# Identity products in TensorE's waits and a final sum shared with TensorE in a four-layer fp32 kernel

### What does this kernel compute?

```python
logits = x2 @ gate_w.T;  probs = softmax(logits);  top_w, top_i = top_k(probs, 8)
pos = sum(cumsum(onehot, axis=0) * onehot, -1) - 1          # place in the expert's list
valid = pos < C                                             # C = 128 rows per expert
h = silu(einsum('ecd,edf->ecf', xg, w_gate)) * einsum('ecd,edf->ecf', xg, w_up)
y = einsum('ecf,efd->ecd', h, w_down).reshape(E * C, d)
out = zeros((T, d)).at[tok].add(y[loc] * flat_w[:, None])   # sum of 8 rows per token
x = x + tanh(g_ffn[1]) * out
```

### Which lines change?

TensorE gets identity x identity products into a PSUM bank (`M7`) that nobody reads then: 22 behind the last logits, and 70 behind the last positions, ahead of the experts' loop. In the final sum tiles 2, 4 and 6 are summed by TensorE, as 8 accumulating products with the identity each, and VectorE only adds the result onto `xres`; the tiles' order becomes 0, 1, 3, 2, 5, 4, 7, 6. Tiles 5 and 6, loaded as a pair before, get a load each, and tile 7 is loaded and summed in two halves. The rest of the diff (not shown beyond one hunk) merges the semaphores `one_done` and `ln_done` into one and counts `a_exp` within `exp1_done`, with waits shifted to match.

```diff
--- before.py
+++ after.py
@@ -40,7 +40,10 @@
 GATE = 2 * NST + 1
 PAIRED = 2 * NST
 LATE = 2 * NST
-SUMS = ((0, 1), (1, 3), (3, 5), (5, 7), (7, 8))
+
+BY_PE = (2, 4, 6)
+ORDER = (0, 1, 3, 2, 5, 4, 7, 6)
+SUMS = ((0, 1), (1, 3), (3, 5), (5, 6), (6, 7))
 
 
 def wait(eng, sem, value):
...
@@ -330,7 +333,8 @@
                                                    sem("h_done"))
         hT_ps, hT_sb, yd_ps, ysb_done = sem("hT_ps"), sem("hT_sb"), sem("yd_ps"), sem("ysb_done")
         msc1, msc2, row_done = sem("msc1"), sem("msc2"), sem("row_done")
-        yk_ld = [sem(f"yk_ld{r}") for r in range(5)]
+        yk_ld = [sem(f"yk_ld{r}") for r in range(7)]
+        load_of = lambda t: yk_ld[next(i for i, (lo, hi) in enumerate(SUMS) if lo <= t < hi)]
         out_done, stored = sem("out_done"), sem("stored")
 
         block = stack.enter_context(nc.Block())
...
@@ -538,8 +542,13 @@
             for i, (lo, hi) in enumerate(SUMS):
                 src = yk_dram[lo * P * TOPK:hi * P * TOPK, :].rearrange("(t p k) d -> p t (k d)", p=P, k=TOPK)
                 sp.dma_start(yall[:, lo:hi, :], src).then_inc(yk_ld[i], 16)
-            for t in range(NT):
-                sp.wait_ge(out_done, t + 1)
+
+            last = yk_dram[(NT - 1) * P * TOPK:NT * P * TOPK, :].rearrange("(p k) d -> p (k d)", k=TOPK)
+            for h in range(2):
+                half = slice(h * TOPK // 2 * DM, (h + 1) * TOPK // 2 * DM)
+                sp.dma_start(yall[:, NT - 1, half], last[:, half]).then_inc(yk_ld[5 + h], 16)
+            for i, t in enumerate(ORDER):
+                sp.wait_ge(out_done, i + 1)
                 b, h = t // 2, t % 2
                 sp.dma_start(out[b, h * P:(h + 1) * P, :], xres[:, t, :]).then_inc(stored, 16)
             sp.wait_ge(stored, 16 * NT)
...
@@ -732,13 +741,13 @@
                 act.activation(z_of(g), z_of(g), ACT.Exp, scale=-1.0).then_inc(exp1_done, 1)
 
             def step_one(g):
-                act.wait_ge(exp1_done, g + 1)
-                act.activation(l_of(g), z_of(g), ACT.Identity, bias=1.0).then_inc(one_done, 1)
+                act.wait_ge(exp1_done, g + 2)
+                act.activation(l_of(g), z_of(g), ACT.Identity, bias=1.0).then_inc(one_ln_done, 1)
 
             def step_ln(g):
-                act.wait_ge(exp1_done, g + 1)
+                act.wait_ge(exp1_done, g + 2)
                 act.wait_ge(round_done, g + 1)
-                act.activation(l_of(g), z_of(g), ACT.Ln, bias=1.0).then_inc(ln_done, 1)
+                act.activation(l_of(g), z_of(g), ACT.Ln, bias=1.0).then_inc(one_ln_done, 1)
 
             act.wait_ge(ld_vec, 96)
             conv_silu(0)
...
@@ -1288,6 +1297,11 @@
                 mm(RT[:, DM + NE:DM + 2 * NE], tri[:, :], fl[:, h], True, False)
                 mm(RT[:, DM + NE:DM + 2 * NE], ones[:, :], cum, False, True).then_inc(pos_ps, 1)
 
+            def keep_busy(count):
+
+                for _ in range(count):
+                    mm(M7[:, 0:P], ident[:, :], ident[:, :], True, True)
+
             for k in range(LAST):
                 t = k - A0
                 if 0 <= t < NU:
...
@@ -1306,6 +1320,8 @@
                 for h, at in tail_at(k, 0):
                     if at == 2:
                         logits(NB - 1, h)
+                        if h == 1:
+                            keep_busy(22)
                 if 0 <= t - 4 < NU - 3:
                     att_out(t - 4)
                 if k + 2 < LATE:
...
@@ -1391,8 +1407,15 @@
                    columns(t, r, low, 4 * DM + r % 2 * DM, DM), True, True).then_inc(yd_ps, 1)
 
             pe.wait_ge(pos_used, NT)
+            keep_busy(70)
             pe.wait_ge(ld_pre, 24 * (NSLOT + NMORE))
             run_steps(pe, NE, 8, [(0, xg_turn), (1, gate_up), (2, h_turn), (3, down)], cuts=(NSLOT + NMORE,))
+
+            for i, t in enumerate(BY_PE):
+                pe.wait_ge(load_of(t), 16)
+                for r in range(TOPK):
+                    ins = mm(bank(i)[:, 0:DM], ident[:, :], yall[:, t, r * DM:(r + 1) * DM], r == 0, r == TOPK - 1)
+                ins.then_inc(yd_ps, 1)
 
         @block.vector
         def _(dve):
...
@@ -1836,14 +1859,31 @@
 
             run_steps(dve, NE, 8, [(1, gated), (2, rows), (3, weigh)])
 
-            for t in range(NT):
-                y = yall[:, t]
-                dve.wait_ge(yk_ld[(t + 1) // 2], 16)
-                link(dve.tensor_tensor(y[:, 0:4 * DM], y[:, 0:4 * DM], y[:, 4 * DM:8 * DM], ALU.add))
+            def four(y):
                 link(dve.tensor_tensor(y[:, 0:2 * DM], y[:, 0:2 * DM], y[:, 2 * DM:4 * DM], ALU.add))
                 link(dve.tensor_tensor(y[:, 0:DM], y[:, 0:DM], y[:, DM:2 * DM], ALU.add))
-                dve.scalar_tensor_tensor(out=xres[:, t, :], in0=y[:, 0:DM], scalar=tg[:, 3:4], in1=xres[:, t, :],
-                                         op0=ALU.mult, op1=ALU.add).then_inc(out_done, 1)
+
+            def onto(t, total):
+                return dve.scalar_tensor_tensor(out=xres[:, t, :], in0=total, scalar=tg[:, 3:4], in1=xres[:, t, :],
+                                                op0=ALU.mult, op1=ALU.add)
+
+            for t in ORDER:
+                y = yall[:, t]
+                if t in BY_PE:
+                    dve.wait_ge(yd_ps, NE + 1 + BY_PE.index(t))
+                    onto(t, bank(BY_PE.index(t))[:, 0:DM]).then_inc(out_done, 1)
+                elif t < NT - 1:
+                    dve.wait_ge(load_of(t), 16)
+                    link(dve.tensor_tensor(y[:, 0:4 * DM], y[:, 0:4 * DM], y[:, 4 * DM:8 * DM], ALU.add))
+                    four(y)
+                    onto(t, y[:, 0:DM]).then_inc(out_done, 1)
+                else:
+                    dve.wait_ge(yk_ld[5], 16)
+                    four(y[:, 0:4 * DM])
+                    link(onto(t, y[:, 0:DM]))
+                    dve.wait_ge(yk_ld[6], 16)
+                    four(y[:, 4 * DM:])
+                    onto(t, y[:, 4 * DM:5 * DM]).then_inc(out_done, 1)
 
 
 _INS = ['x', 'ctx_1024', 'mask_BxS2_bf1', 'g_xattn', 'g_ffn', 'L0_xattn_in_proj_w', 'L0_xattn_conv_w',
```

More of the change, by code:

```diff
@@ L280, in flamingo_kernel @@
         stacked, rows_st, rows_ld, zero_done = sem("stacked"), sem("rows_st"), [sem("rows_ld0"), sem("rows_ld1")], sem("zero_done")
-        tanh_done, a_exp, a_neg = sem("tanh_done"), sem("a_exp"), sem("a_neg")
+        tanh_done, a_neg = sem("tanh_done"), sem("a_neg")
         ctxT_ps, ctxT_sb, scaled, inT_ps, inT_sb = (sem("ctxT_ps"), sem("ctxT_sb"), sem("scaled"), sem("inT_ps"),
@@ L286, in flamingo_kernel @@
         xdbl_ps, xdbl_sb, rests, mid_sb = sem("xdbl_ps"), sem("xdbl_sb"), sem("rests"), sem("mid_sb")
-        dt_ps, abs_done, exp1_done, ln_done = sem("dt_ps"), sem("abs_done"), sem("exp1_done"), sem("ln_done")
-        one_done, round_done, clamp_done = sem("one_done"), sem("round_done"), sem("clamp_done")
+        dt_ps, abs_done, exp1_done, one_ln_done = sem("dt_ps"), sem("abs_done"), sem("exp1_done"), sem("one_ln_done")
+        round_done, clamp_done = sem("round_done"), sem("clamp_done")
         relu1_done, dt_done, dtu_done = sem("relu1_done"), sem("dt_done"), sem("dtu_done")
@@ L750, in _ @@
             act.activation(tg[:, :], gates[:, :], ACT.Tanh).then_inc(tanh_done, 1)
-            act.activation(aexp, alog, ACT.Exp).then_inc(a_exp, 1)
+            act.activation(aexp, alog, ACT.Exp).then_inc(exp1_done, 1)
             middle(0)
@@ L1458, in step_round @@
             def step_round(g):
-                dve.wait_ge(one_done, g + 1)
+                dve.wait_ge(one_ln_done, 2 * g + 1)
                 link(dve.scalar_tensor_tensor(out=d_of(g), in0=l_of(g), scalar=-1.0, in1=z_of(g), op0=ALU.add, op1=ALU.subtract))
@@ L1463, in step_log @@
             def step_log(g):
-                dve.wait_ge(ln_done, g + 1)
+                dve.wait_ge(one_ln_done, 2 * g + 2)
                 link(dve.tensor_tensor(d_of(g), l_of(g), d_of(g), ALU.subtract))
@@ L1480, in _ @@
             step_round(0)
-            dve.wait_ge(a_exp, 1)
+            dve.wait_ge(exp1_done, 1)
             dve.tensor_scalar(aneg, aexp, -1.0, None, ALU.mult).then_inc(a_neg, 1)
```

### Where does the old version spend its time?

The page is one execution under the profiler, slowest core; times in us unless marked ns, Lnnn a source line. Parts: engine busy times, 40 slices in busy tenths (PEclk is TensorE's granted clock), DMA queues, the critical chain, the costliest instruction groups (busy, mean ns, idle before and its releaser), DMA issues. The chain is left out here.

```text
span 625.8 us, 10828 instructions
## 1 busy us (share of the span) xinstructions
PE 521.4 (83%) x2656; PEld 401.3 (64%) x2664; DVE 449.9 (72%) x1397; ACT 369.4 (59%) x998; POOL 284.7 (45%) x289
## 2 busy tenths in 40 slices
PE   7887777778999999999989999999813999999500
PEld 5432443445677887778878789998602888888400
DVE  4559986877979788787676585477530888888658
ACT  2898967647969678695655856656411554545200
POOL 1416544534666466664047127107632455556500
PEclk9877798998999999999999999999955999999855
DMA  7225667555533122200982029302294458986295
GB/s 254 78 75 122 193 173 193 153 172 172 174 102 102 32 77 96 101 2 15 304 241 82 11 69 361 118 1 101 100 318 144 131 158 283 295 270 204 104 398 205
DMA packets 88602, 96.74 MB, mean 155 GB/s; under 512 B 7234, under 2 KB 80602, under 8 KB 87530
## 3 DMA queue, kind: packets, MB, share of 16 engines
q1 hardware_dynamic: 77498, 75.66, 40.2%
q0 software_dynamic: 6144, 17.34, 7.5%
q10 hardware_dynamic: 4912, 3.17, 1.9%
HBM read 60.20 MB, written 35.78 MB: 153 GB/s over the span
## 5 line engine op out<-in xcount | busy, mean ns | idle before, releaser
L985 PE MATMUL ps<-big 128*128 128x256 f32 (+6 forms) x1856 | 434.9, 375 | 29.7 <-DVE ps L1496 9.4
L985 PEld LDWEIGHTS ps<-big 128*128 128x128 f32 (+2 forms) x1864 | 300.8, 182 | 114.0 <-DVE ps L1496 24.1
L615 POOL TENSOR_TENSOR big<-big 128x512 f32<-128x512 f32 x64 | 86.9, 1359 | 123.6 <-DVE big L1505 102.5
L650 POOL DMA_INDIRECT dispatched<-big x64 | 62.7, 980 | 75.1 <-DVE big L1714 41.0
L679 POOL DMA_INDIRECT expert_out<-big x64 | 61.4, 960 | 56.9 <-issue 39.6
L862 ACT ACTIVATE big<-big 128x256 f32<-128x256 f32 x128 | 57.9, 502 | 42.4 <-DVE big L1627 42.4
L1616 DVE CUSTOM_DVE_ANT_0 big<-ps,big 128x256 f32<-128x256 f32 x128 | 49.0, 419 | 33.4 <-PE ps L985 31.0
L851 ACT ACTIVATE big<-big 128x256 f32<-128x256 f32 x128 | 63.4, 499 | 1.0 <-DVE big L1616 0.4
L769 ACT ACTIVATE big<-big 128x255 f32<-128x255 f32 x128 | 56.9, 498 | 1.3 <-issue 0.9
L965 ACT ACTIVATE big<-ps 128x256 f32<-128x256 f32 x64 | 24.6, 384 | 42.1 <-PE ps L1361 41.9
L985 PE MATMUL ps<-big,ident 128*128 128x512 f32 x68 | 44.5, 743 | 1.2 <-POOL big L615 0.9
(11 more groups left out here) (208 smaller groups left out, 650.6 us busy)
## 6 DMA issues: line engine op xcount, KB each, us to landing
dispatched<-initrec SPq DMA_DIRECT2D x8, 1092.0 KB, 9.5
big<-dispatched SPq DMA_DIRECT2D x32, 273.0 KB
big<-state_rows SPq DMA_DIRECT2D x16, 512.0 KB, 5.3
expert_out<-zeros SPq DMA_DIRECT2D x8, 1024.0 KB, 8.0
big<-in_L_ffn_w_gate SPq DMA_DIRECT2D x32, 256.0 KB
big<-in_L_ffn_w_up SPq DMA_DIRECT2D x32, 256.0 KB
big<-in_L_ffn_w_down SPq DMA_DIRECT2D x32, 256.0 KB
big<-expert_out SPq DMA_DIRECT2D x3, 2048.0 KB, 14.0
```

The lines of the kernel that those rows point to most:

```text
L615: pool.tensor_tensor(place, hst[s % 2], c_row(s), ALU.mult).then_inc(prod_done, 1)
L650: pool.indirect_dma_start(xg_dram, bass.IndirectOffsetOnAxis(loc[:, (2 * b + h) % 4, i:i + 1], 0), rec[:, (2 * b + h) % 4, :], None).then_ ...
L985: mm = lambda o, a, b, s, e, **k: pe.matmul(o, a, b, start=s, stop=e, **k)
```

### How fast was the old version?

| | |
|---|---|
| time, median of 3 | 625.25 us (623.26 to 625.87) |
| the profiled execution: time, its span | 627.51 us, 625.8 us |
| busy share of the span: PE, DVE, ACT, POOL | 83%, 72%, 59%, 45% |
| mean granted TensorE clock | 0.917 |
| granted clock by 40 slices | 9877798998999999999999999999955999999855 |

### What was expected?

It took TensorE's low clock after idling before the experts, and VectorE's final adds, then the loads until about 618 us, as bounds: 625.25 - 2.0 - 3.6 = 619.6 us, range 616.8 to 622.4.

### What happened to the run time?

The kernel now needs 0.7% less time.

| | before | after |
|---|---|---|
| median, same session | 624.13 us (7 runs) | 619.87 us (7 runs, 616.59 to 622.47) |
| ratio, 95% interval | | 0.993 (0.9906 to 0.9954) |
| profiled execution: time, span | 627.51, 625.8 us | 616.59, 614.9 us |
| mean granted TensorE clock | 0.917 | 0.959 |

The change saves 4.3 us of 624 by the medians. The profiled execution of after is 3.3 us faster than the median of its kernel, so the two spans, 10.9 us apart, overstate the change. Nearly 5 us of that distance lie ahead of it: the last position products start at 459.81 us before and at 454.86 us after, where of the change only the merged semaphores and the 22 products, in a wait, have run. So what follows is measured in stretches that start and end near the change.

A forecast was written before the change was run, and what follows sets the result against it.

The forecast's parts named there:

- The two mechanisms that it named: Identity products keep TensorE's clock up before the experts, 2.0 us; three final-sum tiles move from VectorE to TensorE, 3.6 us.
- a base that was too high: The time of the kernel before, 625.25 us, from which the forecast subtracted its two gains.
- The identity products were to bring 2.0 us of 2.4: Ahead of the experts: last dispatch about 0.4 us earlier, first experts about 2 us faster; 2.0 us of 2.4 counted.
- the gain may be lost where the clock falls in the idle time left before expert 0: Before expert 0: about 2.5 us stays idle, and the clock had earlier fallen some 2.5 us after work ended.
- Of the 7 us that TensorE takes off VectorE, 3.6 were to arrive at the end: Final sum: VectorE saves 7 us, but loads move until about 618 us, so the end comes at 620.1, 3.6 us sooner.
- The way to a slower kernel: Before expert 0: 70 identities at half clock take 30 us and hold it by 12 us, about 633 us; slower 0.05.
- TensorE's share of the sum was to cost 3.4 us a tile: Final sum: TensorE's three tiles take 3.4 us each, the first near twice that at half clock, done by about 617.
- The smaller loads and merged semaphores were to cost nothing: Final sum's finer loads and the merged semaphores: claimed to cost nothing here.

### Why was the prediction right, and in what it was not?

The prediction said 619.6 us, the kernel took 619.87 us. The two mechanisms that it named are there. That the total is so close is luck: a base that was too high cancelled a gain that was counted too high.

- **The main cause: two savings on the path, one at each end of the experts, and a loss that they bring about together.** TensorE's three tiles take VectorE's adds off the end of the kernel, and the clock is up when expert 0 begins. With the new final sum alone the kernel was 3.3 us faster than before (ratio 0.9948, 0.9924 to 0.9973); with identity products alone 1.6 us (22 and 70 of them) to 2.3 us (22 and 74); with both 3.1 us (ratio 0.995) to 4.3 us (ratio 0.993) in two sessions. In the session that measured both parts and the whole, the whole change was no faster than its final sum alone, 0.995 beside 0.9948. The loss is in the final stretch, where the whole change keeps 1.2 to 1.9 us of the 3.7 us that the sum saves alone.
- **The identity products were to bring 2.0 us of 2.4: the mechanism was right, the size about right where it works.** In all four traces of kernels with 70 products and the new final sum (the change twice, once with the old loads, once with 24 products more) the first dispatch came 0.46 us sooner behind the last position products, the first weighted rows came 5.59 us after expert 0's transposes instead of 7.59 us, and the 64 experts took 105.5 to 106.9 us instead of 108.4 to 108.7 us. From the last position products to the last down product it took 123.9 to 125.3 us in the five traces in which the clock held, and 127.3 and 128.3 us in the two without products. That is 2.0 to 4.4 us, with a spread between traces of 1 us and more, so the term's size is known no closer.
- **The prediction said that the gain may be lost where the clock falls in the idle time left before expert 0: that risk was real.** With the 22 and 70 products alone the rows landed 0.3 to 0.5 us later behind the last product (1.49 us of idle time, 0.95 to 1.22 us in the four), the clock fell to 0.50 while TensorE was at work again, and the experts took 108.4 us. The prediction thought of a fall during the idle time; it came 1.9 us after its end. With 74 products the clock held and the experts took 106.3 us, but the rows had landed sooner in that trace, so that the length of the idle time decides is argued and not shown. The Trainium skill (TensorE: Matmul & The Clock Gate, "What's actually happening") says that the point where the clock changes varies from run to run with the phase at which a kernel's work falls; that agrees with a fall in one of these five traces, though the length of the idle time differs too.
- **Of the 7 us that TensorE takes off VectorE, 3.6 were to arrive at the end: this is the step that failed in the changed kernel.** The stretch from the first final load's issue to the end took 32.0 us before and 30.1 to 30.8 us in three traces (the change twice, once with the old loads): 1.2 to 1.9 us arrived. The sum was right as far as it went: without the identity products the stretch was 28.3 us, 3.7 us less. What was missing was a wait that the prediction had no row for. TensorE, which was idle in this stretch before, now needs new instructions in it. In the changed kernel they were fetched in the middle of the loads, by one transfer of 1.0 us on one DMA engine, and tiles 3 and 4 were in 16.1 to 16.3 us after the issue instead of 14.7 to 14.8 us. Everything behind them shifted. With 24 idle products put ahead of the loads that transfer ended 3 us before them, tiles 3 and 4 landed after 14.7 us, and the stretch took 28.3 us. So the position of the transfer decides. The packet records fit the size: for the 1.0 us of the transfer one of the 16 load packets under way is missing, the packet that starts at its end took 0.85 us instead of 0.31, some 1.5 us in all if both fall on one engine (the records name none), and VectorE waits for the whole load. Why that packet took so long is open.
- **The identities and the sum are thus coupled.** The transfers of this queue follow TensorE's program: with only the 92 products added the profile counts 22 of them instead of 21, with the sum alone 21, with both 23. So products ahead of the experts move the place in the program at which instructions are fetched: there was no such transfer in the last stretch before, none with the sum alone, and one with both. The Trainium skill (Runtime: NRT & Kernel Launch, "Instruction fetch mechanics") says that instructions come in blocks of 16 KiB through a DMA queue of the sequencer's own, and that the cost is mostly hidden. The transfers of the profile are such blocks (16 KB each); here one of them was not hidden.
- **The base was too high.** The prediction subtracted 5.6 us from 625.25 us, a median of three runs. Over seven runs the kernel before took 624.13 us, so a gain of 4.3 us led to nearly the same time: the gain was counted 1.3 us too high, the base 1.1 us.
- **The way to a slower kernel, the 70 products at half clock holding expert 0 back, did not happen.** They began at full clock and took 15.90 us, 0.114 us a record, against 15.1 us forecast. The 22 products had kept that clock: behind them the first two position records took 0.43 to 0.44 us in six traces, and 0.69 us in the two without them.
- **TensorE's share of the sum was to cost 3.4 us a tile: it took 3.72 us at full clock.** The first tile took 5.2 to 5.9 us in the three traces with the late tiles. Nothing waited for the difference: VectorE went on to the tiles from PSUM without a wait.
- **The smaller loads and merged semaphores were to cost nothing: held, as far as the spread shows.** The old loads in the changed kernel gave 0.9931 beside 0.995, and a last stretch of 30.8 us beside 30.1 and 30.5. Kernels with the merged semaphores reached the last logits at 448.73 to 453.47 us, those with the old ones at 451.19 to 453.68 us.

### What carries over to other kernels?

Filler work that holds TensorE's clock is safer when it reaches close to the end of the wait: size it by the latest landing seen. The one trace with 1.49 us of idle time, 0.3 us more than any that kept the clock, had given back what the filler had kept for the experts; one trace does not show that the idle time was the reason. An engine that gets work in a stretch where DMA sets the end also brings its instruction transfers there: look for the instruction queue in that stretch, and where TensorE has idle time ahead of it, let filler instructions move the transfer out. When a change has two parts, measure each alone: here one part took half or more of what the other gained in its stretch (1.8 to 2.2 of 3.7 us) without touching a line of it.

### What did the runs show of the hardware that was not expected?

- One 16 KB instruction transfer, about 1.0 us on one DMA engine, amid 8 MB of loads at some 420 GB/s, went with a landing 1.3 to 1.6 us later and an end 1.8 to 2.2 us later. For as long as it lasted, 15 instead of 16 load packets were under way, and at the end of the 8 KB packets one engine worked on alone, until 20.7 and 21.3 us after the issue, with all others done by 19.4 us.
- The clock can fall after an idle time is over: in the kernel with the 22 and 70 products alone it went from 1.00 to 0.50 at about 478.0 us, 1.9 us after TensorE had resumed work, and came back between 481 and 482 us, with TensorE busy all the while.
- Executions of these kernels differ by up to 5 us ahead of the experts, and by 2.5 us between two traces of the changed kernel itself (last logits at 448.73 and 451.23 us). TensorE's timelines of before and of the change show the same 16 products at the start:

```profile
8.32 6.06 PE L985 MATMUL ps<-big 128*128 128x256 f32 x16
```

```profile
8.22 3.72 PE L994 MATMUL ps<-big 128*128 128x256 f32 x16
```

  They take 6.06 us in one and 3.72 us in the other, 0.38 us and 0.23 us a record, where a record of this size took 0.26 us at full clock and 0.52 us at half clock in the first experts. The first scans follow 3.2 us apart (26.77 and 23.55 us). The last logits came anywhere from 448.7 to 453.7 us in eight traces, whichever parts of the change were in. That the moment at which the clock rises does this is read from these durations; the profile's clock reads 1.00 in both traces there, and no run isolates it.
